# Two node passes of a two-layer graph network: statistics of a step from four short VectorE operations, and one sum over five tiles

### What is the reference?

```python
def _layernorm(x, axis=-1, eps=1e-05):
    m = jnp.mean(x, axis=axis, keepdims=True)
    v = jnp.var(x, axis=axis, keepdims=True)
    return (x - m) / jnp.sqrt(v + eps)

h = jnp.maximum(_layernorm(x, axis=-1), 0.0)
x = x + _L0_gnn_ref(h, edge_index, L0_gnn_W, L0_gnn_att_src, L0_gnn_att_dst, L0_gnn_bias)
h = jnp.maximum(_layernorm(x, axis=-1), 0.0)
x = x + _L1_gnn_ref(h, src, dst, L1_gnn_W, L1_gnn_attn_src, L1_gnn_attn_dst, L1_gnn_pos_attn_src, L1_gnn_pos_attn_dst)

# inside a layer: per-node products, a softmax over the edges that end in each node,
# and a weighted sum of the source rows; the second layer adds its input once more
ft = (content @ W).reshape(N, H, D)
h = out.reshape(N, H * D)
return h + feat
```

### What does the change do?

Per step, the five aggregations of a tile's statistics are replaced by four operations on all five tiles: the difference of the two half means, the sums of half means and half squares, the scaled square of the difference, and their sum. ScalarE's square root divides by the row length, and the last factor of the normalization takes the sum of the half means times -0.5. In the second pass the addition of the normalized rows runs once for the five tiles of a step.

```diff
--- before.py
+++ after.py
@@ -742,7 +742,9 @@
         s.ot = sb("out", [P, SL * B, s.OUT - s.lo])
         s.hT = sb("hT", [P, TURNS, S.KC, P])
         s.stats = sb("stats", [P, SL, B, 6])
-        s.mv = sb("mv", [P, SL, B, 2])
+        s.halves = sb("halves", [P, SL, B, 2])
+        s.gap = sb("gap", [P, SL, B])
+        s.m2 = sb("m2", [P, SL, B])
         s.std = sb("std", [P, SL, B])
         s.norm_by = sb("norm_by", [P, SL, 2, B])
         s.x_in = [sem(f"x_in{u}") for u in range(s.XS)]
@@ -852,7 +854,8 @@
         def root(step):
             k, t = step % SL, s.tiles(step)
             need(act, s.moments, step + 1)
-            act.activation(s.std[:, k, 0:t], s.mv[:, k, 0:t, 1], ACT.Sqrt, bias=s.T.eps[:, 0:1]).then_inc(s.rooted, 1)
+            act.activation(s.std[:, k, 0:t], s.m2[:, k, 0:t], ACT.Sqrt, bias=s.T.eps[:, 0:1],
+                           scale=1.0 / s.S.IN).then_inc(s.rooted, 1)
 
         def norm(step, t):
             if t == 0:
@@ -928,10 +931,15 @@
             v.bn_stats(s.stats[:, step % SL, t, :], s.xt[:, (step % s.XS) * B + t, :])
 
         def moments_of(step):
-            v.drain()
-            for t in range(s.tiles(step)):
-                mm = v.bn_aggr(s.mv[:, step % SL, t, :], s.stats[:, step % SL, t, :])
-            mm.then_inc(s.moments, 1)
+            k, t = step % SL, s.tiles(step)
+            stats, gap, halves = s.stats[:, k, 0:t, :], s.gap[:, k, 0:t], s.halves[:, k, 0:t, :]
+            v.drain()
+            v.tensor_tensor(gap, stats[:, :, 1], stats[:, :, 4], ALU.subtract)
+            v.tensor_tensor(halves, stats[:, :, 1:3], stats[:, :, 4:6], ALU.add)
+            v.drain()
+            v.scalar_tensor_tensor(out=gap, in0=gap, scalar=IN / 4.0, in1=gap, op0=ALU.mult, op1=ALU.mult)
+            v.drain()
+            v.tensor_tensor(s.m2[:, k, 0:t], halves[:, :, 1], gap, ALU.add).then_inc(s.moments, 1)
 
         def scales_of(step):
             k, t = step % SL, s.tiles(step)
@@ -939,14 +947,14 @@
             need(v, s.rooted, step + 1)
             v.reciprocal(s.norm_by[:, k, 0, 0:t], s.std[:, k, 0:t])
             v.drain()
-            v.scalar_tensor_tensor(out=s.norm_by[:, k, 1, 0:t], in0=s.mv[:, k, 0:t, 0], scalar=-1.0,
+            v.scalar_tensor_tensor(out=s.norm_by[:, k, 1, 0:t], in0=s.halves[:, k, 0:t, 0], scalar=-0.5,
                                    in1=s.norm_by[:, k, 0, 0:t], op0=ALU.mult, op1=ALU.mult).then_inc(s.scaled, 1)
 
-        def add_rows(n):
-
-            v.drain()
-            v.tensor_tensor(s.bt[:, s.spot(n), :], s.bt[:, s.spot(n), :], s.ht[:, s.spot(n), :],
-                            ALU.add).then_inc(s.evacuated, 1)
+        def add_rows(step):
+
+            at = s.at(step, SL)
+            v.drain()
+            v.tensor_tensor(s.bt[:, at, :], s.bt[:, at, :], s.ht[:, at, :], ALU.add).then_inc(s.evacuated, s.tiles(step))
 
         def evacuate(n):
             step = n // B
@@ -961,8 +969,8 @@
                 need(v, s.base_st[step % SL], 16 * s.visits(step, SL))
             v.tensor_tensor(s.bt[:, s.spot(n), :], s.bank(n)[:, 0:IN],
                             s.xt[:, (step % s.XS) * B + n % B, :], ALU.add).then_inc(s.emptied, 1)
-            if n:
-                add_rows(n - 1)
+            if n and n % B == 0:
+                add_rows(step - 1)
 
         for step in range(2):
             for t in range(B):
@@ -985,7 +993,7 @@
         for n in range(s.end - LAG, s.end):
             evacuate(n)
         if s.layer == 1:
-            add_rows(s.end - 1)
+            add_rows(s.steps - 1)
 
 
 def node_pass0(nc, S, T, x, logits, hx):
```

### What did one profiled run look like?

How to read it: one execution, slowest core, us unless ns; L and a number is a source line. 1 busy time by engine, 2 the same in 40 slices (tenths; PEclk the granted TensorE clock), 3 DMA queues, 4 the chain that set the end, 5 groups by cost and what they waited for, 6 DMA issues and landing times. The chain is left out here.

```text
span 3393.8 us, 56694 instructions
## 1 busy us (share of the span) xinstructions
PE 2655.8 (78%) x11735; PEld 2003.2 (59%) x11735; DVE 2651.6 (78%) x7424; ACT 1493.3 (44%) x3893; POOL 1993.1 (59%) x2041
## 2 busy tenths in 40 slices
PE   0079999698889810799999999999999963766563
PEld 0068888576667610687777777777777751332231
DVE  7777877699999927677778777778877757988885
ACT  0068888588888810233333333333333322443431
POOL 0045555277777760666666666666666655777775
PEclk9999999899999955899999999999999986887776
DMA  1179999588888820344444444444444454556554
GB/s 63 44 272 354 354 355 355 217 291 302 297 302 298 285 56 34 114 131 136 131 129 130 127 129 129 136 132 128 130 129 129 129 134 134 209 203 210 196 202 99
DMA packets 253079, 622.46 MB, mean 183 GB/s; under 512 B 52732, under 2 KB 160735, under 8 KB 242120
## 3 DMA queue, kind: packets, MB, share of 16 engines
q1 hardware_dynamic: 169784, 423.82, 34.6%
q0 software_dynamic: 83088, 196.52, 21.7%
HBM read 279.18 MB, written 366.47 MB: 190 GB/s over the span
## 5 line engine op out<-in xcount | busy, mean ns | idle before, releaser
L911 PE MATMUL psum<-r,n_hT 128*128 128x272 f32 (+1 forms) x3128 | 856.7, 397 | 56.1 <-ACT n_hT L871 56.0
L1624 DVE SCALAR_TENSOR_TENSOR e_out<-psum,e_wts,e_out 128x256 f32<-128x256 f32 x1372 | 660.5, 481 | 174.4 <-issue 114.3
L1420 PE MATMUL psum<-w_high,e_high 128*128 128x512 f32 x1568 | 689.5, 440 | 0.9 <-DVE e_low L1579 0.9
L911 PEld LDWEIGHTS psum<-r,n_hT 128*128 128x128 f32 x3128 | 535.7, 191 | 150.3 <-ACT n_hT L871 93.1
L1420 PE MATMUL psum<-w_high,e_low 128*128 128x512 f32 x1568 | 619.6, 395 | 0.0
L1420 PE MATMUL psum<-w_low,e_high 128*128 128x512 f32 x1568 | 618.9, 395 | 0.0
L847 POOL TENSOR_TENSOR n_h_base<-n_x,bias_b 128x1280 f32<-128x1280 f32 (+1 forms) x79 | 226.9, 2875 | 295.8 <-DMA hx<-n_h_base 206.5
L1335 POOL DMA_INDIRECT heads<-e_fx,e_heads_at x196 | 198.4, 1012 | 333.8 <-DVE e_fx L1597 270.4
L1420 PEld LDWEIGHTS psum<-w_high,e_low 128*128 128x128 f32 x1568 | 295.7, 189 | 68.8
L1420 PEld LDWEIGHTS psum<-w_low,e_high 128*128 128x128 f32 x1568 | 297.6, 190 | 49.2
L1420 PEld LDWEIGHTS psum<-w_high,e_high 128*128 128x128 f32 x1568 | 296.2, 189 | 50.5 <-DVE e_low L1579 1.3
(11 more groups left out here) (436 smaller groups left out, 4972.8 us busy)
## 6 DMA issues: line engine op xcount, KB each, us to landing
hx<-n_h_base SPq DMA_DIRECT2D x78, 1280.0 KB, 5.7
f<-n_out SPq DMA_DIRECT2D x78, 660.0 KB, 6.4
n_x<-in_x_dram SPq DMA_DIRECT2D x78, 640.0 KB, 4.6
n_x<-hx SPq DMA_DIRECT2D x78, 640.0 KB, 5.2
out_dram<-n_base SPq DMA_DIRECT2D x78, 640.0 KB
ulist<-e_fx SPq DMA_DIRECT2D x28, 896.0 KB
flist<-e_fx SPq DMA_DIRECT2D x28, 896.0 KB, 4.5
ulist<-e_h POOLq DMA_DIRECT2D x28, 896.0 KB, 7.4
```

The lines of the kernel that those rows point to most:

```text
L911: mm = nc.tensor.matmul(s.bank(n), s.hT[:, n % TURNS, k, :], s.R[:, k, :], start=k == 0, stop=k == KC - 1)
L1420: mm = nc.tensor.matmul(T.psum[:, u, :], d[:, k % 2, c, :], w[:, c, u * BANK:(u + 1) * BANK], start=c == 0 and n == 0, stop=c == KC - 1 an ...
L1624: mm = v.scalar_tensor_tensor(out=mine, in0=T.psum[:, h // PER, (h % PER) * S.C0:(h % PER + 1) * S.C0], scalar=w[:, h:h + 1], in1=mine, op ...
```

### What were the times without the change?

| | us |
|---|---|
| median of three runs | 3391.61 (3391.49 to 3391.85) |
| the profiled execution | 3395.39 |
| its span in the trace | 3393.8 |

### What was predicted before the run?

The prediction took TensorE, busy throughout, to bound the first node pass and GpSimd's gathers the second. It added 20 us and 0 us to 3391.6 us for 3411 us, range 3386 to 3440 us.

### What happened to the run time?

Run time went up by 1.7%.

| | before | after |
|---|---|---|
| median us | 3391.64 (3391.49 to 3391.85) | 3450.14 (3447.04 to 3454.98) |
| ratio, 95% interval | | 1.0174 (1.0156 to 1.0191) |
| the profiled execution | 3395.39 | 3454.98 |
| its span | 3393.8 | 3453.4 |
| first node pass over, scores cleared from | 649.9 | 693.4 |

The account below looks back on a forecast made before the run.

Parts of the forecast that it names:

- The short operations of the statistics are held until GpSimd's addition is over: First node pass: GpSimd's addition holds the four new operations with two SBUF inputs, 1.95 us, plus 0.25 us by themselves.
- That costs 0.25 us a step, 20 us in all: First node pass: 2.2 us new against 1.1 us free; half the excess, 0.55 us, taken as 0.25 us, 78 steps.
- What the one sum saves disappears in the wait for the gathers: Second node pass: perhaps 0.6 us net saved a step, under 50 us, becomes longer waiting beyond VectorE's 60.4 us.
- So the second stage costs 0 us: Second node pass: 0 us at the end, since VectorE already waits 60.4 us for GpSimd's gathered scores.
- its case for the other side: Holds absorbed in ScalarE's and VectorE's slack, gathers 3% shorter, 12 us in all: 3380 us; chance of faster 0.12.
- The parts can be added: Whole kernel: 0 us from the second pass plus 20 us from the first, on 3391.6 us, gives 3411 us.

### Why was the prediction partly right and too low?

The forecast was 3411 us, with a range of 3386 to 3440 us: 20 us more in the first node pass and nothing in the second stage. The kernel took 3450.14 us instead of 3391.64 us. The main cause of the 58.5 us: the change gives VectorE operations with two inputs in SBUF at places where GpSimd works as well. It costs 43.5 us in the first node pass, where GpSimd's 2.9 us addition holds the short operations of the statistics, and 20.0 us in the second stage, where VectorE's 1.49 us sum holds the gathers (GpSimd's indirect loads of the edge logits) that set its end; what follows took 3.9 us less. With the sum cut into five operations, and with the new short operations of the statistics changed so that none of them has two inputs in SBUF, the kernel took 3387.28 us, 0.9986 (0.9976 to 0.9995) of the time before.

- *The short operations of the statistics are held until GpSimd's addition is over.* Right. The first of them took 1.325 us on average in the first pass (up to 640 us) and 0.17 us where it was free, and it ended with the addition (401.34 and 401.31 us). The timeline of before had shown it on one operation, which ended at 400.94 as the addition ended at 400.92, beside aggregations that ran through. With the statistics in PSUM, so that none of them had two SBUF inputs, the first pass lost 3.5 us instead of 43 to 49 us, although it had two more operations. The Trainium skill states this rule (SBUF — State Buffer, section "Who interferes with whom"): a VectorE operation with two SBUF inputs contends with a GpSimd instruction that reads SBUF, and one with at most one SBUF input, outside the two-port modes, does not. By that rule these holds and their remedy come out as measured, and the traces agree.
- *That costs 0.25 us a step, 20 us in all.* Too small, by two errors. Against 1.1 us that VectorE has free in a step stood 2.2 us of new time; half of the excess was to stay, 0.55 us, and 0.3 us were taken off that because stores would land sooner. Measured were 0.47 us in each of the last 75 steps, 35.2 us. Stores did not land much sooner: 5.6 us after their issue instead of 5.7 us, so no run shows the 0.3 us that were taken off for it. And the start of the pass was left out, where GpSimd runs six additions in a row for 17.1 us: there two operations were held 2.7 us each, and the fourth square root came 8.3 us late.
- *What the one sum saves disappears in the wait for the gathers.* Right as far as it goes: VectorE waited 88.0 us for them instead of 60.4 us. The saving itself, net of the new statistics, was put at 0.6 us a step and was 0.12 us (6.67 instead of 6.79 us). The one sum alone made the step 0.42 us shorter (6.37 us), but the new statistics alone made it 0.36 us longer (7.15 us), which the forecast saving did not allow for.
- *So the second stage costs 0 us.* This step failed. The stage ends with the gathers, and the prediction held their time fixed, or even let it shrink by 12 us in its case for the other side. It let GpSimd hold VectorE, and not VectorE GpSimd. VectorE's sum of 1280 columns has two SBUF inputs too, and a gather that begins inside it waits for its end: 1.92 us for one that began 0.45 us into the sum, 1.00 us for a free one. Over 406 gathers that was 18.3 us. The Trainium skill (SBUF — State Buffer, section "Who interferes with whom") also says that the order of issue decides who blocks. The traces agree for GpSimd's addition, which held VectorE, and for VectorE's sum, which held a gather begun after it. They differ for a gather that began first: 60 sums began while one ran, and took 1.48 us on average, no longer than the 1.51 us of the others. The kernel with the one sum as its only change took 3489.96 us, and with that sum cut into five operations of 0.42 us at the same place 3391.08 us, 0.9992 (0.9983 to 1.0002) of the time before.
- *The parts can be added.* They can't. With the new statistics as the only change the kernel took 3460.77 us and with the one sum as the only change 3489.96 us, each more than both together (3450.14 us); 31 us of the latter lie behind the second stage. In the second stage GpSimd's loop needs 1.30 us for a free gather, and VectorE's loop 6.3 to 7.4 us for a step in these kernels, and often 1.50 us for a tile. Where a held gather brings the two periods together, the same hold comes back each time: with the one sum as the only change, four gathers and one hold of 1.14 us made 6.34 us, the length of a step, and 73 gathers were held, 49 of them for 1.1 us or more. With both parts the sums mostly came 6.63 us apart and the meeting drifted. That the periods are what locks the loops is read from these traces, and no run set a period on purpose.

### What carries over to other kernels?

When an operation of VectorE takes two inputs from SBUF, look in the timeline for what GpSimd does at that time, in both directions, the start of the stage included: GpSimd's long operations hold VectorE's short ones, and VectorE's long ones hold GpSimd's gathers. Merging five small operations into one saves their fixed costs but makes the longest hold 3.5 times as long here (an operation of 1.49 us instead of 0.43 us); issue it in pieces, or take one input from PSUM, and see what the detour costs: here it made a step of the second pass 0.5 us longer than before, which the gathers hid. And where two engines run loops of their own, compare their periods before adding up costs, since a hold can bring them into step.

### What did the runs show that was not expected?

- A gather on GpSimd was held where it began inside VectorE's sum, and not where the sum began 0.06 us after it: 1.92 us for one that began 0.45 us into a sum of 1.49 us, 1.00 us for one that began just ahead of a sum. However long the hold, a held gather ended 0.86 to 0.90 us after a long sum. A gather did not hold VectorE: sums that began during one took 1.48 us.
- Two free-running loops can fall into step. One long operation in a step of 6.34 us cost 1.14 us in most steps; with the new statistics and the old tile-by-tile additions of 0.43 us, often 1.50 us apart, 127 gathers were held for about 0.2 us each.
- With the one sum as the only change, the kernel also lost 31 us in the edge pass, half as much as the holds had cost. VectorE stood still there twelve times for 2.3 to 2.5 us, TensorE waited for it (2.48 us at 1843.89), and in eleven of the twelve cases the granted TensorE clock fell to its lower level, 1.2 GHz, while TensorE stood (0.50 from 1843.5 to 1846.5 us), which is why its mean was 0.98 instead of 1.00. What caused the stops is open.
